# Attention of a two-layer block: row products inside batch 0, first transposed maxima one pair sooner on two queues, value sums copied two exponentials sooner

**Profiler page.** The page is one execution under the profiler, slowest core; times in us unless marked ns, Lnnn a source line. Parts: engine busy times, 40 slices in busy tenths (PEclk is TensorE's granted clock), DMA queues, the critical chain, the costliest instruction groups (busy, mean ns, idle before and its releaser), DMA issues.

```text
span 1007.5 us, 14225 instructions
## 1 busy us (share of the span) xinstructions
PE 840.4 (83%) x4630; PEld 461.7 (46%) x4630; DVE 738.3 (73%) x1561; ACT 632.3 (63%) x1113; POOL 496.3 (49%) x794
## 2 busy tenths in 40 slices
PE   5689999999988988887796999889946559977986
PEld 4312222222212222221475877777733247766774
DVE  6687878788888778862485888858749577966771
ACT  2157777877766777676484777566715736545562
POOL 3715282727265666355552167656657046653211
PEclk9669999999999999898798999999967878978997
DMA  7735454545536264102115266556360000000000
GB/s 238 153 107 186 91 182 97 166 112 152 125 120 160 107 172 124 68 24 109 52 36 177 97 221 247 195 190 217 115 237 10 24 1 1 0 1 11 22 21 32
DMA packets 45477, 110.78 MB, mean 110 GB/s; under 512 B 7886, under 2 KB 20814, under 8 KB 40086
## 3 DMA queue, kind: packets, MB, share of 16 engines
q1 hardware_dynamic: 39260, 97.93, 32.5%
q0 software_dynamic: 4992, 10.36, 3.0%
q10 hardware_dynamic: 1152, 1.58, 0.5%
HBM read 57.65 MB, written 51.03 MB: 108 GB/s over the span
## 4 chain that ended last, share of the span: by engine, by line
PE 49%; DVE 19%; issue 10%; POOL 10%; ACT 8%; DMA 4%; SPq 0%; another core or an unknown queue 0%; POOLq 0%; DVEq 0%; ACTq 0%
PE PS L1083 10%; DVE mx L891 9%; PE PS L1072 6%; PE PS L1053 4%; PE PS L320 4%; PE PS L322 3%; PE PS L321 3%; POOL yd L1298 3%; DMA HT<-xs 2%; ACT E L798 2%; PE PS L1035 2%; PE PS L1020 1%; ACT ov L804 1%; PE PS L2425 1%; PE PS L2428 1%
## 5 line engine op out<-in xcount | busy, mean ns | idle before, releaser
L891 DVE TENSOR_REDUCE mx<-PS 128x2 f32<-128x1024 f32 x256 | 305.5, 1221 | 76.4 <-PE PS L1053 70.6
L798 ACT ACTIVATE E<-PS 128x512 f32<-128x512 f32 x512 | 277.0, 599 | 85.8 <-PE PS L1072 81.7
L1072 PE MATMUL PS<-Q,K 51*128 51x512 bf16 x512 | 166.0, 396 | 10.6 <-ACT E L798 6.9
L1053 PE MATMUL PS<-K,Q 48*128 48x512 bf16 x512 | 140.6, 409 | 27.1 <-DVE mx L891 26.7
L1083 PE MATMUL PS<-E,V 128*9 128x512 f32 x1024 | 140.1, 620 | 19.5 <-ACT ov L804 18.8
L1298 POOL DMA_INDIRECT yd<-yt,goes x92 | 94.6, 1028 | 49.2 <-DVE yt L1474 25.6
L1072 PEld LDWEIGHTS PS<-Q,K 51*128 51x128 bf16 x512 | 37.0, 95 | 162.1 <-ACT E L798 97.2
L1462 DVE TENSOR_TENSOR Gl<-Gf,Gh 128x512 fp32r<-128x512 f32 x117 | 82.2, 719 | 31.6 <-ACT Gh L1333 22.1
L513 POOL DMA_INDIRECT xs<-HT,pos x64 | 63.8, 996 | 79.5 <-ACT E L798 45.2
L1327 ACT ACTIVATE Gf<-PS,WR 128x512 f32<-128x512 f32 x92 | 63.1, 689 | 48.7 <-PE PS L322 39.3
L2336 DVE SCALAR_TENSOR_TENSOR cb<-ye,gt,cb 128x128 f32<-128x128 f32 x224 | 65.5, 366 | 0.0
(11 more groups left out here) (420 smaller groups left out, 1895.1 us busy)
## 6 DMA issues: line engine op xcount, KB each, us to landing
WR<-wsd SPq DMA_DIRECT2D x23, 1028.0 KB
xs<-zero SPq DMA_DIRECT2D x8, 2112.0 KB, 7.4
wsd<-wsp SPq DMA_DIRECT2D x8, 1024.0 KB, 4.1
HT<-xs SPq DMA_DIRECT2D x23, 264.0 KB
dqk<-SPL SPq DMA_DIRECT2D x30, 192.0 KB, 2.8
Q<-dqk SPq DMA_DIRECT2D x14, 384.0 KB
K<-dqk SPq DMA_DIRECT2D x14, 384.0 KB
stage<-in_w SPq DMA_DIRECT2D x9, 516.0 KB
```

The costliest lines, as they stand in the source:

```text
L798: e.activation(E[:, m % 4, n % 4], PS[:, bank["exp", n], :], ACT.Exp).then_inc(*k.inc("exp", n))
L891: e.tensor_reduce(mx[:, 2 * s % 96:2 * s % 96 + 2], PS[:, o:o + 2, :], AX.X, ALU.max, negate=True).then_inc(*k.inc("max", s))
L1053: return e.matmul(PS[:, o + n % 2, :], Q[r, b % 3, h // 2, qt * P:(qt + 1) * P], K[r, b % 3, h // 2, :], start=True, stop=True)
L1072: e.matmul(PS[:, o, :], K[r, b % 3, h // 2, kt * P:(kt + 1) * P], Q[r, b % 3, h // 2, :], start=True, stop=True).then_inc(*k.inc("exp_mm", n))
```

**Starting point.**

| | us |
|---|---|
| median of 3 runs | 1002.78 |
| lowest, highest | 998.81, 1006.16 |
| the profiled execution | 1009.28 |
| its span (first to last instruction) | 1007.5 |
| mean granted TensorE clock in it | 0.909 |

**Reference program.**

```python
x = L0_attn_x
mod = (_silu(L0_c) @ L0_wmod).reshape(8, 6, 1, -1)
sa, ca, ga, sb, cb, gb = (mod[:, i] for i in range(6))
h = _layernorm(x) * (1 + ca) + sa
# attention: 16 heads of 8, q, k, v, o with low-rank updates folded in
energy = einsum('nqhd,nkhd->nhqk', Q, K) / sqrt(8)
attn = softmax(energy)
out = einsum('nhqk,nkhd->nqhd', attn, V)
x = x + ga * lora_linear(out)
h = _layernorm(x) * (1 + cb) + sb      # features of the next stage
x = x + gb * ffn(h)                    # 8 experts of 512, the best two, one shared
```

**Change tried.** Five edits, all in the attention. TensorE's 16 `mod_row` leave the place ahead of the maxima and come in four groups of four inside batch 0, behind units 11, 27, 43 and 59; ScalarE's four `mod_rows` go with them. `mxt(0, 0)` follows the pair `n == 36`. Of the first two transfers of maxima, par 1 is issued by ScalarE, which waits for its own copy first. `ovc` follows the exponentials 19, 35, 51 and 3 in place of 21, 37, 53 and 5. The order on VectorE and GpSimd stays.

```diff
--- before.py
+++ after.py
@@ -574,6 +574,10 @@
                             dqk[b, i, par].rearrange("t (d p) n -> (t d) (p n)", p=8)[:, 512 * first:512 * last]).then_inc(
                     *k.dma(name, b))
 
+            def max_row(e, k, b, hf, par):
+                e.dma_start(Q[64 * par + 48:64 * par + 51, b % 3, 4 * hf:4 * hf + 4],
+                            nms[12 * par:12 * par + 12, hf]).then_inc(*k.dma(f"dmx{hf}", b))
+
             def wait_rows(k, b):
 
                 for i in (0, 1):
@@ -582,9 +586,8 @@
             def sp(e, k):
                 def max_rows(b, hf):
                     k.wait_ge("nms", b, hf)
-                    for par in range(2):
-                        e.dma_start(Q[64 * par + 48:64 * par + 51, b % 3, 4 * hf:4 * hf + 4],
-                                    nms[12 * par:12 * par + 12, hf]).then_inc(*k.dma(f"dmx{hf}", b))
+                    for par in range(2) if b or hf else (0,):
+                        max_row(e, k, b, hf, par)
 
                 def load_w(w):
                     k.wait_ge("wsplit", w - 2)
@@ -842,12 +845,11 @@
                 qk(1, 0)
                 qk(1, 1)
                 v(1)
-                for i in (4, 3):
-                    for c in (0, 1):
-                        mod_rows(i, c)
                 k.wait_ge("p1")
                 e.activation(cv[:, 6:7], W["Alog"], ACT.Exp).then_inc(*k.inc("alog"))
                 rows(0, 0)
+                k.wait_own("nms")
+                max_row(e, k, 0, 0, 1)
                 for b in range(NB):
                     for i in range(0, 64, 2):
                         exp(64 * b + i)
@@ -855,10 +857,12 @@
                         if b + 2 < NB and i == 4:
                             ht(b + 2)
                         if b:
-                            if i == 4:
+                            if i == 2:
                                 ovc(b - 1, 3)
                             if i == 12:
                                 otr(b - 1)
+                        if b == 0 and i in (10, 26, 42, 58):
+                            mod_rows((4, 3)[i // 32], i // 16 % 2)
                         if i == 22:
                             rows(b, 1)
                         if b + 2 < NB:
@@ -866,7 +870,7 @@
                                 qk(b + 2, (i - 28) // 8)
                             if i == 44:
                                 v(b + 2)
-                        if i in (20, 36, 52):
+                        if i in (18, 34, 50):
                             ovc(b, i // 16 - 1)
                         if b and i == (40 if b < NB - 1 else 34):
                             features(b - 1)
@@ -1152,11 +1156,9 @@
                 qk(1, 0)
                 qk(1, 1)
                 vp(1)
-                for x in range(16):
-                    mod_row(x)
                 for n in range(0, LEAD, 2):
                     maxima(n // 2)
-                    if n == 38:
+                    if n == 36:
                         mxt(0, 0)
                 for b in range(NB):
                     for i in range(0, 64, 2):
@@ -1176,6 +1178,9 @@
                                 ot(b - 1)
                             if i == 16:
                                 op(b - 1)
+                        if b == 0 and i in (10, 26, 42, 58):
+                            for x in range(4 * (i // 16), 4 * (i // 16) + 4):
+                                mod_row(x)
                         if i == 22:
                             mxt(b, 1)
                         if b + 2 < NB:
```

**After the run.** New time over old: 0.987, so faster.

| | before | after |
|---|---|---|
| median of 4 runs, us | 1001.0 | 986.98 |
| lowest to highest | 998.81 to 1006.16 | 986.78 to 988.42 |
| ratio of the times, 95% interval | | 0.987 [0.9843, 0.9897] |
| profiled execution | 1009.28 | 986.78 |
| its span | 1007.5 | 985.0 |

The change makes the kernel 1.3% faster, 14.0 us by the medians (the median of before is now that of four runs); by the interval of the ratio the gain lies between 10 and 16 us. The two profiled spans differ by 22.5 us, which is too much: only 12.0 of it lie in the attention. The stages behind it, whose code is the same, took 514.5 us in the one trace and 503.9 in the other, and 498.3 to 507.6 in the twelve traces of the experiments. So the trace of before had a slow draw of the later stages.

A forecast was written before the change was run, and what follows sets the result against it. TensorE was taken as the bound, with removable waits for ScalarE's copy of the sums. Terms -3.5 + 4.1 - 1.35 - 13.1 = -13.9 us took the median from 1002.78 to 988.9; eight in ten from 980 to 1000.

The forecast's parts named there:

- edit 1: The 16 row products leave the lead: the first maximum and the 23 reductions behind it move forward, gain 3.5 us.
- edit 2: The same row products in four groups inside batch 0, 0.89 + 0.13 us each: +4.1 us, bounds 3.6 and 4.9.
- edit 3: End of the lead, transposed maxima one pair sooner, transfers on two queues: a 1.35 us hole goes, bounds 0 and 1.35.
- edit 4: Value sums copied two exponentials sooner, at four sites per batch: 13.1 us gained in all, bounds 8.55 and 18.8.
- D: Copy site at 6 of the next batch, where the copy of `hT` was ahead: gain 0.65 us.
- The late batches: Sooner copy of value sums in batches 4 to 7: gains of 1.4, 1.1, 0.35 and 1.7 us.
- the late batches swallow it: Rival: VectorE's routing and GpSimd's scatters set the end in batches 4 to 7, others gain: 993.5 us; chance 0.17.
- B: Copy site at 38, where a projection stands between: gain 0.75 us.
- C: Copy site at 54: gain 0.45 us.
- Collisions move: Rival: new meetings of VectorE and GpSimd operations in batch 4 or 6 leave 992.5 to 996.1 us; chance 0.08.
- The clock in batch 0: Rival: TensorE's full clock returns later in batch 0, 1016.9 us if all sixteen cycles run at half speed; chance 0.06.

The follow-up runs named there:

- edit 4 alone: The kernel before with only the value sums copied two exponentials sooner: 987.18 us against 998.98, ratio 0.9875 [0.9851, 0.9899].

**Why the prediction was right, by its steps.**

The forecast was 988.9 us and a gain of 13.9; measured were 987.0 and 14.0. The direction and the size are right, and so is the mechanism that carries them. The closeness of the sum is luck in part: terms were off by 1 us and more on both sides, and 14.0 is itself known only to within some 3 us. In the traces up to the end of the attention:

| term | predicted | in the traces |
|---|---|---|
| edit 1, first reduction sooner | -3.5 | -4.6 |
| edit 2, four groups in batch 0 | +4.1 | +5.1 |
| edit 3, end of the lead | -1.35 | -0.86 |
| edit 4, batches 0 to 3 and the D behind | -9.2 | -9.4 |
| batches 4 (behind D) to 7 | -3.9 | -2.3 |
| sum | -13.9 | -12.0 |

- *Edit 1* is the 3.57 us of the row, plus a start that happened to be 1.0 us quicker. In the five traces without the edit the first reduction starts between 32.26 and 33.48, in the nine with it between 28.32 and 29.77, and the two means are 3.5 apart, as predicted.
- *Edit 2* is the term that was mis-sized, beyond its own bounds (3.6 to 4.9). I took 0.89 us for a group by dividing the 32 records of the lead; eight records between other products take 1.09, as the row of line 1040 said, and the delay of the bank is 0.17 rather than 0.13. That makes 1.26 us a group, 1.30 in two of the four, and +5.1 in place of +4.1. For the row products as a whole this turns +0.6 into about +1.5: the sign was right, and the experiment with these edits alone found no gain.
- *Edit 3*: the step that went wrong is "only the hole of 1.35 can go", read as if nothing else held behind it. Of the 1.57 us by which the first exponential product came sooner after the first reduction, VectorE's backlog kept 0.7, and 0.86 reached value product 4. The second queue is worth nothing here. The Trainium skill, "DMA: Bandwidth & Descriptors", on issuing engines not being separate DMA queues, says that issuing from two engines saves only the sequencer's time for the issue; the trace agrees, with 0.44 us at the product.
- *Edit 4*: in batches 0 to 3 each site's gain came out within 0.05 us of its working from the rows, and the experiments with the copy alone (-11.8 us) and later (+43.6, one execution) leave no other reading. This is the term that carries the change.
- *The late batches* were forecast at -3.9 (the prediction's list has nine sites there, not the eight that it says) and show -2.3 against the trace of before. But the four traces with the old order there (before included) need 225.6 to 229.3 us for batches 4 to 7, and the four with the new one (the changed kernel, edit 4 alone, the row products in the gaps and in the middle of a cycle) 223.3 to 226.0: the means, 227.6 and 224.5, are 3.1 apart, and 3.7 without the trace of before. So the term is of the forecast's size as far as traces that differ by up to 3.7 us can tell, and the rival "the late batches swallow it" is wrong. What the forecast didn't have is the price of the wait that ends batch 5: it named the parts as the end of that stretch, and drew from it only that B and C gain nothing there. TensorE's wait for them was there in three of the four old traces (1.45 us), grew to 2.71 with edit 4, and is followed by half clock each time.
- *Collisions move*: right as a mechanism, and at no cost to this change that the traces show. The stretched operations of batch 6 are one of 1.20 us in the trace of before, one of 2.34 in the three others with the old order, and two of 0.96 and 2.33 in the changed kernel; the stretch around them lasts 16.0, 17.9 to 18.0 and 18.0 us. In batch 7 they are of 1.70 and 2.41 us before and 1.57 and 2.33 after. I gave it 0.08; moving the split away in batch 6 was worth 4.6 us of that batch. The Trainium skill, "SBUF — State Buffer", on the two separate sides, says that VectorE and GpSimd take a shared port pair for a whole instruction and the other blocks (of VectorE's operations, by that page, those with two SBUF inputs or in a mode that uses both ports); the trace agrees: in batches 6 and 7 each stretched operation ends within 0.15 us of the GpSimd operation beside it (in batch 6 of the changed kernel at 401.5 with the split's cast and at 403.9 with its subtraction).
- *The clock in batch 0* did not come back later. In the changed kernel it is 0.61 from 60 to 62 us and 1.00 from there on, some 8 us behind the first exponential product; before, it is 0.78 from 66 to 68, again 7 to 8 us behind it.

**What to carry to other kernels.**

A wait of one engine for a copy that another makes in order is worth its idle time if the copy can go to a place where what it needs is just ready: work one site through from its rows, with the item that is pushed back, and multiply. Work that leaves a stretch bounded by another engine and enters one bounded by its own is no saving; look first for gaps that hold it, and check its length at the clock that the gaps have. When a stage becomes faster on one engine, look at the engine that hands over last (here GpSimd): a wait for it can grow (1.45 to 2.71 us here), and a few us of waiting can cost as much again through the clock. And one trace of before is not enough for stretches in which engines meet by chance: what looked like 6 us given back was there in three more traces of the old order.

**What the runs showed of the hardware.**

- Operations of 8 to 64 columns on VectorE, 0.17 to 0.24 us long, took 0.96 to 2.41 us beside a GpSimd cast or subtraction of 1024 columns. Moving the GpSimd work a few us took these away in batches 6 and 7; in batch 6 the next meeting (1.60 us in place of 0.28) cost less.
- One idle stretch of 4.2 us on TensorE in batch 7 was followed by work at half clock: 32.16 us of TensorE work became 27.97 without it, and of the 7.3 us by which the stretch shrank only 3.5 were the stretched operations. Half clock followed idle stretches of 2.71 us in batch 5 and 2.81 in batch 6 too.
- The same 16 products cost 3.57 us in a row, 5.1 right behind value products, 3.1 in the middle of cycles and 1.1 in the gaps of the lead.
- In batches 1 to 3 each step repeats to 0.01 us between the traces of kernels with the same order there (the one with the later copies left aside); the spread of the traces comes from the start (up to 0.6 us in the first step of batch 0), from batches 4 to 7 (225.6 to 229.3 us with one order of work) and from the stages behind (498.3 to 514.5).
